# Projections three slots ahead, joined P@V products and a reordered start in a two-layer cross-attention kernel

## What was changed

Queries and keys are projected three slots ahead, so the tile `qk` has a third buffer; the transposed probabilities `PTs` get a third one too. Where two layer-0 units, an even one and the one after it, lie in adjacent slots, their products P@V are issued together in the later unit's slot, and their output projections together one slot later; the output projections now stand before the products in a slot. The first block has four staging tiles instead of two, and part of its subtractions and clears go to GpSimd. The later weights begin in slot 0 and not in slot -8, one every two slots and not one in each, through two buffers. The slices of the queries' weights and the first output weights stand ahead of the other plain weights in the queue. Some slots of other jobs are shifted by one to three, and the last matmul of a layer-1 output now has 128 rows (zeros outside the 32 that count).

```diff
-    L1_SLOT = [6, 7, 9, 10, 11, 13, 14, 15, 17, 18, 22, 26, 27, 29, 33, 37, 41, 45, 49, 53]
+    L1_SLOT = [6, 7, 9, 10, 11, 13, 14, 15, 17, 18, 22, 26, 27, 29, 34, 37, 41, 45, 49, 53]
     LAST_L1_SLOT = list(range(4, 14)) + list(range(20, 30))
     L0_SLOT = [s for s in range(STEP) if s not in L1_SLOT]
-    NORM_SLOT = {(0, 0): -12, (0, 1): -2, (1, 0): 25, (1, 1): 40, (2, 0): 52, (2, 1): 65, (3, 0): 60, (3, 1): 71}
-    FF_SLOT = [55, 55, 55, 55, 55, 68, 68, 68, 68, 68]
-    Q1_SLOT = [62, 74]
+    NORM_SLOT = {(0, 0): -12, (0, 1): -2, (1, 0): 25, (1, 1): 40, (2, 0): 52, (2, 1): 65, (3, 0): 61, (3, 1): 71}
+    FF_SLOT = [56, 56, 56, 56, 56, 68, 68, 68, 68, 69]
+    Q1_SLOT = [62, 73]
     PREP_SLOT = [23, 30]
-    LATER_SLOT, SPLIT_LAG, COPY_LAG = -8, 2, 3
+    LATER_SLOT, PLAIN_SLOT, SPLIT_LAG, COPY_LAG = 0, -2, 2, 3
     SLICE_SLOT = {"kc": 14, "vc": 14}
-    VIP_SLOT = 55
-    K1_SLOT = (54, 58)
+    VIP_SLOT = 58
+    K1_SLOT = (52, 58)
     PT_LAG, PV_LAG, OUT_LAG = 1, 2, 3
+
+    QK_LEAD = 3
...
-        qk = sb("qk", [128, 2, 3, HT])
+        qk = sb("qk", [128, 3, 3, HT])
...
-        PTs = sb("PTs", [128, 2, 512])
+        PTs = sb("PTs", [128, 3, 512])
...
-        hT = sb("hT", [128, F, HT])
-        later = sb("later", [128, 3, INNER])
-        lt = hT[:, 0:2, :].rearrange("p a b -> p (a b)")[:, 0:HB * C].rearrange("p (b c) -> p b c", c=C)
+        later = sb("later", [128, 2, INNER])
+
+        hT = later[:, 0, :].rearrange("p (t n) -> p t n", t=F)
+        lt = sb("lt", [128, HB, C])
...
-        TEMP = [q1st_full[:, 0:INNER], q1st_full[:, INNER:2 * INNER]]
+        TEMP = [q1st_full[:, 0:INNER], q1st_full[:, INNER:2 * INNER],
+                vc_slice[:, :, :, :, :].rearrange("p i c h n -> p (i c h n)")[:, 0:INNER]]
...
-                    (rest_of(w), TEMP[0], None, INNER, [copied_to(q[:, :, 2, :], TEMP[0], 128)])]
+                    (rest_of(w), TEMP[2 - 2 * a], None, INNER, [copied_to(q[:, :, 2, :], TEMP[2 - 2 * a], 128)])]
...
+        RESTS = [i for i, x in enumerate(SPLITS) if x[2] is None]
...
-        stage = [SE[:, 0:3, :].rearrange("p a b -> p (a b)"), qk[:, :, :, :].rearrange("p a i b -> p (a i b)")]
+        stage = [SE[:, 0:3, :].rearrange("p a b -> p (a b)")] + [later[:, 0, :], later[:, 1, :], kx[1][:, :, :, :].rearrange("p a e n -> p (a e n)")[:, 0:INNER]]
...
-                for i, (parts, _, _, n, _) in enumerate(SPLITS + [((), None, None, 0, ())] * 2):
-                    if i >= 2:
-                        sp.wait_ge(stage_used, i - 1)
-                        for dst, src in SPLITS[i - 2][4]:
-                            sp.dma_start(dst, src.bitcast(fp32)).then_inc(copied, 16)
-                    for src, p0, p1 in parts:
-                        sp.dma_start(stage[i % 2][p0:p1, 0:n], src).then_inc(stage_in[i % 2], 16)
-                    if i == 1:
-                        for dst, src in EARLY:
-                            sp.dma_start(dst, src, allow_slow_non_contiguous=True).then_inc(early_in, 16)
+                def load(i):
+                    for src, p0, p1 in SPLITS[i][0]:
+                        sp.dma_start(stage[i % 4][p0:p1, 0:INNER], src).then_inc(stage_in[i % 4], 16)
+
+                for i in range(4):
+                    load(i)
+                for dst, src in EARLY:
+                    sp.dma_start(dst, src, allow_slow_non_contiguous=True).then_inc(early_in, 16)
+                for i in range(len(SPLITS)):
+                    sp.wait_ge(stage_used, i + 1)
+                    if i in RESTS:
+                        sp.wait_ge(low_used, RESTS.index(i) + 1)
+                    if i + 4 < len(SPLITS):
+                        load(i + 4)
+                    for dst, src in SPLITS[i][4]:
+                        sp.dma_start(dst, src.bitcast(fp32)).then_inc(copied, 16)
                 sp.wait_ge(early_in, 16 * len(EARLY))
                 sp.wait_ge(copied, 16 * sum(len(x[4]) for x in SPLITS))
             @block.scalar
             def _(act):
-                count, copies = [0, 0], 0
-                for i, (parts, hi, lo, n, out_copies) in enumerate(SPLITS):
-                    count[i % 2] += 16 * len(parts)
-                    if out_copies and copies:
-                        act.wait_ge(copied, 16 * copies)
-                    copies += len(out_copies)
-                    act.wait_ge(stage_in[i % 2], count[i % 2])
-                    nc.scalar.activation(hi, stage[i % 2][:, 0:n], mybir.ActivationFunctionType.Copy)\
+                count = [0, 0, 0, 0]
+                for i, (parts, hi, lo, n, _) in enumerate(SPLITS):
+                    count[i % 4] += 16 * len(parts)
+                    act.wait_ge(stage_in[i % 4], count[i % 4])
+                    nc.scalar.activation(hi, stage[i % 4][:, 0:n], mybir.ActivationFunctionType.Copy)\
                         .then_inc(hi_done, 1)
             @block.vector
             def _(dve):
                 nc.vector.memset(gv[:, :, :, :], 1.0)
-                nc.vector.memset(kx[0][:, :, :, :], 0.0)
-                nc.vector.memset(kx[1][:, :, :, :], 0.0)
+                nc.vector.memset(qk[:, :, :, :], 0.0)
                 for i, (parts, hi, lo, n, _) in enumerate(SPLITS):
-                    s = stage[i % 2]
+                    s = stage[i % 4]
                     dve.wait_ge(hi_done, i + 1)
                     if lo is not None:
                         nc.vector.tensor_tensor(lo, s[:, 0:n], hi.bitcast(fp32), ALU.subtract).then_inc(stage_used, 1)
                     else:
-                        nc.vector.tensor_tensor(hi[M:2 * M], s[M:2 * M, 0:n], hi[M:2 * M].bitcast(fp32), ALU.subtract)
-                        nc.vector.tensor_tensor(hi[3 * M:4 * M], s[3 * M:4 * M, 0:n], hi[3 * M:4 * M].bitcast(fp32),
-                                                ALU.subtract).then_inc(stage_used, 1)
+                        nc.vector.tensor_tensor(hi[M:2 * M], s[M:2 * M, 0:n], hi[M:2 * M].bitcast(fp32), ALU.subtract)\
+                            .then_inc(stage_used, 1)
                 dve.wait_ge(stage_used, len(SPLITS))
-                nc.vector.memset(qk[:, :, :, :], 0.0)
...
+                done(g.memset(kx[0][:, :, :, :], 0.0))
+                for i in RESTS:
+                    hi, s, rows = SPLITS[i][1], stage[i % 4], slice(3 * M, 4 * M)
+                    pool.wait_ge(hi_done, i + 1)
+                    g.tensor_tensor(hi[rows], s[rows, 0:INNER], hi[rows].bitcast(fp32), ALU.subtract).then_inc(low_used, 1)
+                    pool.wait_ge(low_used, RESTS.index(i) + 1)
+                pool.wait_ge(stage_used, len(SPLITS))
+                g.memset(kx[1][:, :, :, :], 0.0)
...
+        def product_slot(u):
+            t = SLOT_OF[u]
+            other = UNIT_AT.get(t + 1)
+            paired = u[0] == "l0" and u[2] % 2 == 0 and other is not None and other[0] == "l0"
+            return t + PV_LAG + (1 if paired else 0)
...
+        products_at = slots((product_slot(UNIT_AT[t]), UNIT_AT[t]) for t in sorted(UNIT_AT))
+        outputs_at = slots((product_slot(UNIT_AT[t]) + OUT_LAG - PV_LAG, UNIT_AT[t]) for t in sorted(UNIT_AT))
...
-        later_at = slots((LATER_SLOT + i, i) for i in range(len(LATER)))
+        later_at = slots((LATER_SLOT + 2 * i, i) for i in range(len(LATER)))
...
-            if l0_at(t + 2) is None:
+            if l0_at(t + QK_LEAD) is None:
                 return []
-            g, n = l0_at(t + 2)[1:]
+            g, n = l0_at(t + QK_LEAD)[1:]
...
-                        if i >= 3:
-                            sp.wait_ge(S["later_used"], i - 2)
+                        if i >= 2:
+                            sp.wait_ge(S["later_used"], i - 1)
                         for src, p0, p1 in LATER[i][0]:
-                            sp.dma_start(later[p0:p1, i % 3, 0:LATER[i][3]], src).then_inc(S[f"later_in{i % 3}"], 16)
-                    if t == LATER_SLOT:
-                        for dst, src in PLAIN:
-                            sp.dma_start(dst, src, allow_slow_non_contiguous=True).then_inc(plain_in, 16)
+                            sp.dma_start(later[p0:p1, i % 2, 0:LATER[i][3]], src).then_inc(S[f"later_in{i % 2}"], 16)
...
+                    if t == PLAIN_SLOT:
+                        sp.dma_start(PLAIN[0][0], PLAIN[0][1], allow_slow_non_contiguous=True).then_inc(wo_in, 16)
+                    if t == LATER_SLOT + 1:
+                        for dst, src in PLAIN[1:]:
+                            sp.dma_start(dst, src, allow_slow_non_contiguous=True).then_inc(plain_in, 16)
...
-                        last = mm(ps[:, 0:C], o1T[96:128, 128:256], small[96:128, :], start=False, stop=True)
+                        last = mm(ps[:, 0:C], o1T[:, 128:256], w_rest[:, :], start=False, stop=True)
...
-                        keys = qk[:, n % 2, 1:3, :]
+                        keys = qk[:, (NL0 * g + n) % 3, 1:3, :]
...
-                    if t - PV_LAG in UNIT_AT:
-                        probs_v(UNIT_AT[t - PV_LAG])
```

(62 more changed lines are left out.)

## What the kernel has to compute

```python
n = _layer_norm(x, ln1_g, ln1_b)
x = x + _attention(n, n, a1_wq, a1_wk, a1_wv, a1_wo, a1_bo)
n = _layer_norm(x, ln2_g, ln2_b)
x = x + _attention(n, context, a2_wq, a2_wk, a2_wv, a2_wo, a2_bo)
x = _geglu_ff(_layer_norm(x, ln3_g, ln3_b), ff_w1, ff_b1, ff_w2, ff_b2) + x
...
scores_t = jnp.einsum('bhsd,bhtd->bhst', q, k_t) * attn_scale
probs_t = jax.nn.softmax(scores_t, axis=-1)
text_out = jnp.einsum('bhst,bhtd->bhsd', probs_t, v_t)
...
fused = attn_scores + SEM_SCALE * sem
probs_ip = jax.nn.softmax(fused, axis=-1)
...
out = out @ W_out + b_out
out = out + residual
```

## Baseline

| | before |
|---|---|
| median of 3 runs | 3989.46 us (3987.18 to 3990.53) |
| the profiled execution | 3982.39 us, its span 3980.5 us |
| TensorE matmul busy | 3739.4 us (94%) |
| ScalarE busy | 2681.3 us (67%) |
| VectorE busy | 2467.3 us (62%) |
| GpSimd busy | 1335.4 us (34%) |
| busy share of the 16 DMA engines, q1 | 27.1% |

### Profiler output for the unedited kernel

How to read it: one execution, slowest core, us unless ns; L and a number is a source line. 1 busy time by engine, 2 the same in 40 slices (tenths; PEclk the granted TensorE clock), 3 DMA queues, 4 the chain that set the end, 5 groups by cost and what they waited for, 6 DMA issues and landing times.

```text
span 3980.5 us, 88581 instructions
## 1 busy us (share of the span) xinstructions
PE 3739.4 (94%) x29632; PEld 3369.5 (85%) x29632; DVE 2467.3 (62%) x7790; ACT 2681.3 (67%) x8309; POOL 1335.4 (34%) x1655
## 2 busy tenths in 40 slices
PE   1799999999999999999999999999999999999988
PEld 0688888989888898888889888898888889888877
DVE  3546666675666667666665666666566665666645
ACT  1667767677676767767676776767667676776754
POOL 1224333243333424333332333324333342333323
PEclk9999999999999999999999999999999999999996
DMA  7341322313232231322314132231322213132220
GB/s 205 89 124 49 105 64 75 99 42 114 60 92 75 59 111 45 112 59 84 88 43 120 49 101 67 73 99 45 109 61 88 81 48 119 48 103 64 70 70 11
DMA packets 222441, 320.56 MB, mean 81 GB/s; under 512 B 31440, under 2 KB 179248, under 8 KB 222000
## 3 DMA queue, kind: packets, MB, share of 16 engines
q1 hardware_dynamic: 222000, 314.91, 27.1%
HBM read 275.18 MB, written 14.42 MB: 73 GB/s over the span
## 4 chain that ended last, share of the span: by engine, by line
PE 72%; DVE 10%; ACT 10%; issue 4%; POOL 2%; DMA 1%; SPq 0%; ACTq 0%; DVEq 0%
PE PS L714 10%; PE PW L694 9%; PE PV L750 8%; PE PT L736 8%; PE PG L572 6%; PE PG L564 4%; PE PG L547 4%; ACT SE L880 4%; PE PV L760 3%; PE PG L550 3%; PE PG L549 3%; PE PG L548 3%; PE PG L640 2%; ACT qk L806 2%; DVE sums L1088 2%
## 5 line engine op out<-in xcount | busy, mean ns | idle before, releaser
L1234 POOL TENSOR_TENSOR SE<-SE,rs 128x512 f32<-128x512 f32 (+1 forms) x640 | 557.7, 871 | 1913.9 <-DVE rs L1093 1913.9
L880 ACT ACTIVATE SE<-PS,mx 128x128 f32<-128x128 f32 (+2 forms) x3840 | 982.0, 346 | 208.2 <-DVE qq L1117 139.7
L1088 DVE TENSOR_REDUCE sums<-SE 128x4 f32<-128x512 f32 (+1 forms) x640 | 366.9, 573 | 462.6 <-ACT SE L880 459.1
L866 ACT ACTIVATE PTs<-PT 128x512 f32<-128x512 f32 (+2 forms) x960 | 575.4, 599 | 92.3 <-PE PT L736 72.3
L736 PE MATMUL PT<-ident,SE 128*128 128x128 f32 (+2 forms) x3840 | 590.9, 277 | 28.8 <-POOL SE L1234 28.6
L1077 DVE TENSOR_REDUCE mx<-PS 128x4 f32<-128x512 f32 (+2 forms) x960 | 502.5, 523 | 98.5 <-PE PS L714 82.8
L736 PEld LDWEIGHTS PT<-ident,SE 128*128 128x128 f32 (+2 forms) x3840 | 476.6, 146 | 50.9 <-POOL SE L1234 37.6
L694 PE MATMUL PW<-w_o,OTs 128*128 128x160 f32 x2560 | 505.9, 320 | 1.0 <-ACT OTs L858 1.0
L1226 POOL TENSOR_TENSOR n<-qq,p_half 128x4 f32<-128x4 f32 x320 | 323.5, 1011 | 456.7 <-DVE qq L1117 456.6
L694 PEld LDWEIGHTS PW<-w_o,OTs 128*128 128x128 f32 x2560 | 366.6, 190 | 75.8 <-issue 74.0
L750 PE MATMUL PV<-PTs,v_sb 128*64 128x128 f32 (+1 forms) x5120 | 425.8, 288 | 0.0
(11 more groups left out here) (200 smaller groups left out, 7869.0 us busy)
## 6 DMA issues: line engine op xcount, KB each, us to landing
q_slice<-q_split SPq DMA_DIRECT2D x640, 192.0 KB, 2.4
vc_slice<-vc_split SPq DMA_DIRECT2D x160, 512.0 KB, 3.6
kc_slice<-kc_split SPq DMA_DIRECT2D x160, 256.0 KB, 2.7
q1st<-q_hi SPq DMA_DIRECT2D x320, 32.0 KB, 1.9
k1st<-k_hi SPq DMA_DIRECT2D x160, 38.5 KB, 1.9
xres<-in_x_dram SPq DMA_DIRECT2D x32, 160.0 KB, 2.3
q1st<-q_lo SPq DMA_DIRECT2D x160, 32.0 KB, 1.9
out_dram<-x SPq DMA_DIRECT2D x64, 80.0 KB, 1.6
```

Of the source, the lines that this page charges most:

```text
L866: a_(PTs[0:J, place % 2, :], PT[0:J, :], ACT.Copy).then_inc(S["pts_done"], 1)
L880: last = a_(SE[:, place % 4, J * i:J * i + J], PS[place % 2][:, step * i:step * i + J], ACT.Exp, bias=mx[:, place % 2, i:i + 1])
L1088: v.tensor_reduce(sums[:, n % 2, :], SE[:, place % 4, 0:4 * J].rearrange("p (i j) -> p i j", j=J), AX, ALU.add)\
L1234: gp.tensor_tensor(e, e, rs[:, n % 2, :].unsqueeze(2).to_broadcast([128, 4, J]), ALU.mult)\
```

## Timing with the edit

Faster: a run takes 1.5% less time than it did.

The kernel after takes 3926.08 us (3924.41 to 3927.09, 4 runs) against 3988.32 us before (3983.52 to 3990.53, 4 runs). The ratio is 0.9845 with a 95% interval of 0.9828 to 0.9862: 62 us faster.

A forecast was written before the change was run, and what follows sets the result against it. The prediction took TensorE to bound the steady groups, with only the start different. Its terms were 3989 - 34 (start) - 25 (lead) - 12 (joining) + 5 (uneven slots) = 3923 us, range 3885 to 3960.

The forecast's parts named there:

- The start, forecast at 34 us: Before the steady groups: first scores about 27 us sooner by moving later weights to slot 0, plus 7 us from staging tiles.
- the wait of 5.07 us that the tiles were to remove: In the first block, at 37.15: four staging tiles take most of such waits, one and a half of them, 7 us.
- I take back nothing: Start: copied parts in slots 2 to 12 can hold two slots back, but TensorE works below them; 34 us stays whole.
- The joined products, forecast at 12 us: Steady groups: joining halves changes between kinds of matmul in 240 pairs, at a guessed 0.05 us a pair, 12 us gained.
- The cost of uneven slots: Steady groups: a two-product slot follows one with none; transposes' waits for GpSimd, 19.1 us, may grow by 5 us.
- The lead, forecast at 25 us: Steady groups: projecting three slots ahead removes about 25 of 31.0 us of the scores' waits for copied queries and keys.
- The rival by which TensorE would wait 0.2 us in every slot: Working slots: joined pairs and split parts make TensorE wait for ScalarE, 190 us, ending near 4100 us; chance of slower 0.04.

## Afterwards

### Why the total was right and its terms were not

**The main cause.** The kernel gained 62 us, from 3988.3 to 3926.1 us. A kernel that has only the new start and the changed buffers, with the old slots (the schedule tables of before) and without the longer lead and the joined products, took 3933.8 us, 55 us less than before; lead, joining and new slots together earned another 8 us. That does not make lead and joining small, for their worth depends on the slots. With the old slots they earned 14.5 us (3933.8 to 3919.3), with the new ones 83 us (4009.1 to 3926.1), most of which only made good what the new slots cost without them, 75 us (3933.8 to 4009.1).

In the two traces the 55.2 us between the spans are 22.1 us of the start, 19.5 us of the middle and 13.6 us of the last stretch (cut at the first and at the last transpose of a context tile). The start's part is shown by a run: with the later and the plain weights put back ahead of the first scores the kernel took 3953.5 us, 27.4 us more, all of it in the start; some 11 us of this is a slower copy chain of that run. In the other two TensorE's granted clock differs, 1.2 GHz being its lower level and 2.4 GHz the upper one. The middle had 40.9 us at 1.2 GHz before and 20.4 us after, worth up to 10 us at half speed. In the last stretch it was 98 against 67 us, but with the old slots put back in the kernel after it was 100 us and the stretch only 6.1 us longer, so by this comparison some 6 of the 13.6 us go with the slots and the clock together. No run held the clock fixed, so its part is argued and not shown. And why the kernel with only the new start and buffers had 6.8 us at 1.2 GHz in its middle, not 40.9 us, stays open.

**The start, forecast at 34 us, measured at 22.** The forecast was that the first scores would come 27 us sooner because ScalarE no longer stands in the later weights' queue, and 7 us sooner because of four staging tiles. They came at 52.07 us instead of 86.19 us, 34.1 us sooner, and 6.5 us of it is the block. But the block's size was met by another way than the one given: the wait of 5.07 us that the tiles were to remove stayed, at 5.10 us, and the gain came from one of 15.11 us that fell to 1.61 us. The next step failed: "I take back nothing". By the first transpose of a context only 22.1 us were left. The six copied parts needed 46 us after (69.78 to 115.97) as before, and they now hold up working slots. From the first scores to that transpose TensorE took 97.5 us instead of 85.5 us, with 10.7 us more idle time and only 1.4 us more busy time; one wait of P@V for ScalarE's copy alone was 5.07 us. Its time at 1.2 GHz in the start rose from 17.1 to 40.9 us with that, but so little added busy time shows that the waits took back the 12 us, not slower matmuls. The Trainium skill's page "TensorE: Matmul & The Clock Gate", section "What's actually happening", says that the throttled state is the default and that activity releases it; the trace agrees, with a granted clock of 0.50 from 100 to 120 us, where TensorE was busy 8.54 of 20 us.

**The joined products, forecast at 12 us, were mis-sized.** The guess was 0.05 us a pair. The starts in the timelines show 0.37 us in one place (2.48 us for two units, 2.11 us for a pair), and joining alone took 60.7 us off TensorE's busy time in the middle, 0.25 us for each of the 240 pairs. The distances between starts of single units already stood in the trace of before (0.59 and 0.65 us). The cost of uneven slots, forecast at 5 us as longer waits of the transposes for GpSimd, was 17.9 us of more idle time, and not at GpSimd: that wait is 8.7 us with joining and 8.9 us without, while the wait of the transposes for ScalarE's copies is 35.3 us with and 22.4 us without. With the joining undone the kernel took 3971.0 us, 45 us more.

**The lead, forecast at 25 us, was mis-sized too.** The mechanism was right: the 33.0 us of waits of the scores for queries and keys fell to nothing. Undone alone it cost 50 us (3976.5 us): in the middle TensorE was idle 27.5 us more and busy 17.0 us more, with 44.1 instead of 20.4 us at 1.2 GHz, and the start was 4.2 us longer.

**What the forecast did not see: the shifted slots.** The prediction gave them no term. Without lead and joining they lengthen the middle from 3548.1 to 3624.0 us, and the kernel with all else of the change but the old slots took 3919.3 us, 6.8 us less than the kernel after. With the clock taken out (half of the time at 1.2 GHz taken off the length) they cost 24 us of the middle in the kernel after, of which 20.5 us are idle time. One wait that comes with them can be read off the diff: the norm of layer 1's input moved from slot 60 to 61, its transpose follows one slot later, and the projection that reads it stayed in slot 62, the same slot. TensorE waits there 15 times, 26.2 us in all, in each kernel with the new slots, and this wait is in none with the old ones. It was not tried alone, and it is not the net cost: with the old slots, lead and joining another wait, of the layer-0 projections for VectorE's copy `v_sb`, stands in the middle with 35.7 us, which the kernel after does not have. Against this, the new slots leave the last stretch with less time at 1.2 GHz (60 to 67 us in all kernels that have them, 98 to 106 us in those that do not), and 6 to 10 us shorter.

**So the sum was right by errors that cancel.** Forecast: 34 for the start, 32 for the middle (25 + 12 - 5), nothing for the end, 66 us. Measured in the traces: 22.1, 19.5 and 13.6 us. Within the middle, a gain of lead and joining of some 25 us with the clock taken out, and some 8 us of the buffers and the matmul, met a loss of 24 us by the slots, and the clock added 10 us; all four are estimates at half speed. That the total came within 3 us of the forecast is luck. The rival by which TensorE would wait 0.2 us in every slot did not come: its idle time in the middle rose by 78.5 us, not by 190 us, and busy time fell by more. Its price was also added up wrongly: 3989 + 190 - 34 is 4145 us, not near 4100.

### What to carry to other kernels

Price the joining of like matmuls by distances between starts, with the neighbour's start as the end; durations of overlapping matmuls hide it. When a schedule table is changed together with the mechanism, test the table alone: here it cost 75 us without the mechanism and 7 us with it. And where TensorE is the bound, compare the time at each clock level before explaining a difference of one per cent, and look at the spread between executions for what it costs: here 20 us in one and the same kernel.

### What the runs showed of the hardware

- Short stretches at 1.2 GHz stand in the middle of work that is 94 to 97% busy. The one looked at began after two microseconds with TensorE busy for 1.02 of them. Their number went from 2 to 15 between kernels that differ in slots, lead and joining alone, which by the estimate at half speed moves the middle by up to 22 us. In the kernel with the later weights put back they stand in the same places as in the kernel after, 28 us later, so the schedule has a part in where they come. It does not settle all: the mean granted clock of the kernel before went from 0.974 to 0.982 between executions.
- The same subtraction of 32 x 1280 numbers took 4.1 us on GpSimd and 1.48 us on VectorE. In the first block it ended 2.8 us after VectorE's half of the last part, and GpSimd's last clear, 2.67 us more, ended the block at 36.60 us. Both halves one after the other on VectorE would have ended at 32.6 us, an estimate from 2 x 1.48 us, so moving this last one saved nothing:

```profile
29.65 1.48 DVE L278 TENSOR_TENSOR w_v_rem<-later,w_v_rem 32x1280 fp32r<-32x1280 f32 x1 [4.87 <-ACT w_v_rem L265]
29.76 4.12 POOL L328 TENSOR_TENSOR w_v_rem<-later,w_v_rem 32x1280 fp32r<-32x1280 f32 x1 [10.76 <-ACT w_v_rem L265]
```
